# Attention scores in four groups of 32 contraction rows, with two masked key copies, all issued together

## The edit

Before, bank j got one product of 64 contraction rows (four heads) by 512 columns (four masked copies of 128 keys), issued one by one among other work. After, bank j gets two products of 32 rows (two heads) by 256 columns (two masked copies), one from each half of the channels, and all eight are issued in one call. So a bank holds other heads than before, and the places where the head counts are translated. The setup host array and the mask have two columns in place of four.

```diff
--- before.py
+++ after.py
@@ -49,6 +49,13 @@
 assert NTILE >= T + E - 1
 
 
+def head_of(j, m):
+    return m // 2 * (NH // C) + 2 * j + m % 2
+
+
+PLACE = {head_of(j, m): 4 * j + m for j in range(BANKS) for m in range(4)}
+
+
 def build(nc, x, consts, w_in, b_qk, b_v, w_out, b_out, r_w, r_b, w1, w2, out):
     ctx = ExitStack()
     with ctx:
@@ -70,7 +77,7 @@
         part = sb("part", [P, 1])
         rank_i = sb("rank_i", [P, E], I32)
         rank = sb("rank", [P, E])
-        heads4 = sb("heads4", [P, 4])
+        heads2 = sb("heads2", [P, 2])
         eps = sb("eps", [P, 4])
         power = sb("power", [P, 4])
         zero4 = sb("zero4", [P, 4])
@@ -157,7 +164,7 @@
         xg = xin[:, 0:SLOTS, 0:2, :]
         xn2 = xT1[:, :, :, :, :].rearrange("p u c r n -> p (u c r n)")[:, 0:SLOTS * 2 * D]\
             .rearrange("p (s t c) -> p s t c", s=SLOTS, t=2)
-        kT = onehot[:, :, :].rearrange("p e t -> p (e t)").rearrange("p (c m n) -> p c m n", c=C, m=8)[:, :, 0:4, :]
+        kT = onehot[:, :, :].rearrange("p e t -> p (e t)").rearrange("p (c m n) -> p c m n", c=C, m=8)[:, :, 0:2, :]
         probs = count[:, :, :].rearrange("p e t -> p (e t)").rearrange("p (n k) -> p n k", k=P)
         probsT = place[:, :, :].rearrange("p e t -> p (e t)").rearrange("p (n k) -> p n k", k=P)
 
@@ -270,7 +277,7 @@
                 sp.dma_start(r_b_s[r * E:(r + 1) * E, :], r_b.rearrange("(e a) -> e a", a=1)).then_inc(w_rout_in, 16)
             for u in range(2, U1):
                 load_x(u, u)
-            sp.dma_start(heads4[:, :], consts).then_inc(const_in, 16)
+            sp.dma_start(heads2[:, :], consts).then_inc(const_in, 16)
             sp.dma_start(b_qk_s[:, :], b_qk).then_inc(const_in, 16)
             sp.dma_start(w_in_s[:, :, :], w_in).then_inc(w_attn_in, 16)
             sp.dma_start(w_out_s[:, :, :], w_out).then_inc(w_attn_in, 16)
@@ -688,8 +695,8 @@
 
                 dve.wait_ge(k_psum, i + 1)
                 dve.scalar_tensor_tensor(
-                    kT[:, g, :, :], b_v_k[:, g * P:(g + 1) * P][:, None, :].broadcast_to([P, 4, P]),
-                    b_qk_s[:, C + g:C + g + 1], heads4[:, :, None].broadcast_to([P, 4, P]), ALU.add, ALU.mult)\
+                    kT[:, g, :, :], b_v_k[:, g * P:(g + 1) * P][:, None, :].broadcast_to([P, 2, P]),
+                    b_qk_s[:, C + g:C + g + 1], heads2[:, :, None].broadcast_to([P, 2, P]), ALU.add, ALU.mult)\
                     .then_inc(k_done, 1)
 
             def maxima(j, i):
@@ -850,7 +857,7 @@
                 for m in range(4):
                     last = act.activation(probs[:, 4 * j + m, :], probs[:, 4 * j + m, :], ACT.Exp, scale=-1.0,
                                           bias=nmax[:, 4 * j + m:4 * j + m + 1],
-                                          accum_out=psum[:, 4 * j + m:4 * j + m + 1])
+                                          accum_out=psum[:, head_of(j, m):head_of(j, m) + 1])
                 last.then_inc(exp_done, 1)
 
             act.wait_ge(bias_made, 1)
@@ -1018,7 +1025,7 @@
                     v_pair = v[:, pair, :, :].rearrange("p e m -> p (e m)")
                     last = pe.matmul(b_o[rows_h, pair // 4 * P:(pair // 4 + 1) * P],
                                      v_pair[:, h % 2 * 2 * DH:(h % 2 + 1) * 2 * DH],
-                                     probsT[:, h, :], start=(h % 2 == 0), stop=(h % 2 == 1))
+                                     probsT[:, PLACE[h], :], start=(h % 2 == 0), stop=(h % 2 == 1))
                 last.then_inc(o_psum, 1)
 
             def project(i):
@@ -1056,17 +1063,21 @@
                     pe.wait_ge(att_done, i)
                 projected(b_o, 0, q_psum)
 
-            def scores(j, i):
+            def scores(i):
 
                 pe.wait_ge(q_done, i + 1)
-                pe.wait_ge(k_done, i * C + 1 + j // 2)
+                pe.wait_ge(k_done, i * C + C)
 
                 if not isinstance(i, int) or i:
                     pe.wait_ge(pt_dve, i * (BANKS - 1))
                     pe.wait_ge(pt_act, i)
-                half = slice(j % 2 * P // 2, (j % 2 + 1) * P // 2)
-                pe.matmul(bank[j][:, :], qT[half, j // 2, :], kT[half, j // 2, :, :].rearrange("p m n -> p (m n)"),
-                          start=True, stop=True).then_inc(s_psum, 1)
+                for c in range(C):
+                    for j in range(BANKS):
+                        two = slice(j * 2 * DH, (j + 1) * 2 * DH)
+                        last = pe.matmul(bank[j][:, c * 2 * P:(c + 1) * 2 * P], qT[two, c, :],
+                                         kT[two, c, :, :].rearrange("p m n -> p (m n)"), start=True, stop=True)
+                        if c == C - 1:
+                            last.then_inc(s_psum, 1)
 
             def turn_probs(j, i):
                 pe.wait_ge(exp_done, i * BANKS + j + 1)
@@ -1102,11 +1113,8 @@
 
             pe.wait_ge(idx_done, 2)
             pe.wait_ge(ones_set, 1)
-            scores(0, 0)
-            scores(1, 0)
-            scores(2, 0)
+            scores(0)
             turn_x(0, 0, False)
-            scores(3, 0)
             hidden(0, 0, 0)
             turn_probs(0, 0)
             turn_x(1, 1, True)
@@ -1134,15 +1142,11 @@
                 hidden(1, n + 1, i)
                 queries(i, True)
                 outputs(1, n + 1, True)
-                scores(0, i)
+                scores(i)
                 turn_x(2, n + 2, True)
                 if last:
                     hidden(2, n + 2, i)
-                scores(1, i)
-                if last:
                     outputs(2, n + 2, True)
-                scores(2, i)
-                scores(3, i)
                 turn_probs(0, i)
                 if not last:
                     hidden(2, n + 2, i)
@@ -1180,7 +1184,7 @@
     w2[HID, :, :D] = np.asarray(L0_ffn_bias2)
     w2[:HID, :, D] = np.asarray(L0_ffn_bias1).T
 
-    consts = np.arange(P)[:, None] // DH % 4 == np.arange(4)[None, :]
+    consts = np.arange(P)[:, None] // DH % 2 == np.arange(2)[None, :]
     arrays = {
         "x": np.asarray(L0_attn_x),
         "consts": consts.astype(np.float32),
```

## The computation

```python
xn = layernorm(x)                                  # x: 4 x 2048 x 256
xi = xn.reshape(4, 4, 512, 256)[:, :, 0::4, :]      # 16 segments of 128 tokens
q, k, v = split(xi @ w_in.T + b_in)                 # 16 heads of 16
p = softmax(where(causal, q @ k.T / 4, -1e9))
attention = (p @ v) @ w_out.T + b_out               # put back at every fourth token, zeros elsewhere
e = argmax(xn @ router_w.T + router_b)              # one of 32 experts per token
y = relu(relu(xn @ w1[e] + b1[e]) @ w2[e] + b2[e])  # 256 -> 64 -> 256
out = x + attention + y
```

## The kernel as it stood

| what | before |
| --- | --- |
| timed runs, median (lowest to highest) | 467.08 us (463.65 to 468.43), 3 runs |
| profiled execution, first to last instruction | 463.9 us |
| mean granted TensorE clock | 0.861 of full |
| busy: PE, PEld | 337.2 us (73%), 232.3 us (50%) |
| busy: DVE | 305.3 us (66%) |
| busy: POOL | 268.7 us (58%) |
| busy: ACT | 233.4 us (50%) |

### Profiler output for the unedited kernel

One profiled execution on the slowest core, in us unless ns is written; L12 is line 12 of the kernel. 1 busy time (PEld: TensorE's weight loads), 2 busy tenths in 40 slices (PEclk: granted clock), 3 DMA queues, 4 the chain that ended last, 5 costly groups with the idle time before them and its releaser, 6 DMA issues.

```text
span 463.9 us, 10144 instructions
## 1 busy us (share of the span) xinstructions
PE 337.2 (73%) x2550; PEld 232.3 (50%) x2550; DVE 305.3 (66%) x1079; ACT 233.4 (50%) x803; POOL 268.7 (58%) x409
## 2 busy tenths in 40 slices
PE   0596670534486979898799887989889898898750
PEld 0464450412245655665557556566566664656430
DVE  5368969689764386685767857758677485775510
ACT  3676870023271375574656636647457374663510
POOL 6365540076546666667666766666776666665420
PEclk9958886555558899999989999999999899997955
DMA  7898868011024353343433534435344354343055
GB/s 242 310 307 300 311 258 212 10 31 51 0 68 133 96 135 118 112 126 120 128 108 107 146 104 135 136 102 160 108 131 127 93 148 119 83 100 69 2 87 94
DMA packets 47099, 60.59 MB, mean 131 GB/s; under 512 B 8382, under 2 KB 39464, under 8 KB 46893
## 3 DMA queue, kind: packets, MB, share of 16 engines
q1 hardware_dynamic: 35790, 37.24, 25.4%
q0 software_dynamic: 11296, 23.20, 20.3%
HBM read 26.65 MB, written 23.13 MB: 107 GB/s over the span
## 4 chain that ended last, share of the span: by engine, by line
POOL 24%; issue 23%; DMA 16%; DVE 14%; PE 14%; SPq 2%; POOLq 2%; ACT 1%; DVEq 0%; ACTq 0%
POOL xin L427 12%; POOL out L457 8%; DMA xin<-rows,gcol 5%; DMA xin<-in_x 4%; DMA xa<-xTa 4%; DMA rows<-xin 3%; PE bank L995 3%; DVE count L704 2%; PE bank L1068 2%; PE bank L1027 2%; PE bank L1043 2%; DVE xT L642 1%; PE bank L985 1%; DVE at_slot L618 1%; DVE yb L651 1%
## 5 line engine op out<-in xcount | busy, mean ns | idle before, releaser
L457 POOL DMA_INDIRECT out<-yb,scol x96 | 97.6, 1017 | 78.3 <-issue 56.5
L427 POOL DMA_INDIRECT xin<-rows,gcol x96 | 94.9, 989 | 29.8 <-issue 29.2
L851 ACT ACTIVATE count<-count,nmax 128x128 f32<-128x128 f32 x256 | 99.0, 388 | 9.8 <-DVE nmax L704 9.7
L704 DVE CUSTOM_DVE_ANT_0 count<-bank,causal 128x128 f32<-128x128 f32 x256 | 56.9, 287 | 24.7 <-PE bank L1068 23.5
L642 DVE TENSOR_SCALAR xT<-xin 128x256 f32<-128x256 f32 x96 | 38.2, 438 | 51.8 <-DMA xin<-rows,gcol 51.5
L1068 PE MATMUL bank<-onehot,qT 64*128 64x512 f32 x128 | 52.2, 656 | 3.1 <-DVE onehot L690 2.6
L1074 PE MATMUL bank<-ident,count 128*128 128x128 f32 x256 | 41.7, 287 | 13.6 <-ACT count L851 13.3
L995 PE MATMUL bank<-w_now,hT 65*128 65x256 f32 x192 | 50.7, 387 | 0.8 <-DVE hT L670 0.8
L825 ACT ACTIVATE xT<-bank 128x512 f32<-128x512 f32 x48 | 28.7, 597 | 44.7 <-PE bank L974 39.8
L851 ACT ACTIVATION_READ_ACCUMULATOR count<-count,nmax 128x1 f32 x256 | 47.8, 187 | 0.0
L832 ACT ACTIVATE hT<-bank,w_now 64x128 f32<-64x128 f32 x64 | 23.3, 364 | 47.6 <-PE bank L985 47.2
(11 more groups left out here) (120 smaller groups left out, 556.1 us busy)
## 6 DMA issues: line engine op xcount, KB each, us to landing
rows<-xin SPq DMA_DIRECT2D x16, 516.0 KB, 4.6
xin<-in_x SPq DMA_DIRECT2D x16, 512.0 KB, 5.3
w_now<-w_s SPq DMA_DIRECT2D x96, 65.3 KB
w_now<-w_s SPq DMA_DIRECT2D x96, 64.0 KB
w_s<-in_w SPq DMA_DIRECT2D x1, 2088.1 KB
w_s<-in_w SPq DMA_DIRECT2D x1, 2048.0 KB
xa<-xTa SPq DMA_DIRECT2D x16, 128.0 KB
out<-att POOLq DMA_DIRECT2D x1, 1920.0 KB, 14.4
```

The costliest lines, as they stand in the source:

```text
L427: pool.indirect_dma_start(out=xg[:, s, t, :], out_offset=None, in_=rows[:, :], in_offset=bass.IndirectOffsetOnAxis(ap=gcol[:, s, t:t + 1], ...
L457: pool.indirect_dma_start(out=out_rows[:, :], out_offset=bass.IndirectOffsetOnAxis(ap=scol[:, s, t:t + 1], axis=0), in_=yb[:, s, t, :], in ...
L704: last = dve.tensor_tensor_reduce(probs[:, h, :], bank[j][:, m * P:(m + 1) * P], causal[:, :], 1.0, HIGH, ALU.add, ALU.min, nmax[:, h:h + 1])
L851: last = act.activation(probs[:, 4 * j + m, :], probs[:, 4 * j + m, :], ACT.Exp, scale=-1.0, bias=nmax[:, 4 * j + m:4 * j + m + 1], accum_ ...
```

## Timing with the edit

The kernel now needs 1.2% less time.

The changed kernel takes 462.2 us (median of 20 runs, 457.82 to 468.07), the kernel before 468.33 us in the 20 runs beside it, of which the three told with its profile are part. The ratio is 0.9876, with a 95% interval of 0.9846 to 0.9906: 1.2% faster, or 5.8 us. The kernels of the experiments stood beside further runs of the kernel before (468.52 us for the first four, 467.57 us for the last two).

The account below looks back on a forecast made before the run. The prediction took GpSimd's indirect transfers to set the loop's pace; 1 to 2 us from small waits, 1 us at the first segment and about 0.5 us at the end summed to 3 us, so 464.0 us, range 459 to 470.

Parts of the forecast that it names:

- GpSimd sets the pace: In the changed loop, GpSimd's four indirect transfers of about 1.0 us per pair of expert tiles bound each 6.2 to 6.5 us step.
- The faster score products: Four overlapping 32-row groups on TensorE: a segment's scores take 1.2 to 1.5 us, some 1.6 us less TensorE time per segment.
- The third transposition: The third transposition of x on TensorE now queues behind all scores: about 0.3 us later.
- Small waits, 1 to 2 us: GpSimd's scatters that wait for a pair's sum, 19.9 us in 11 cases, give back 1 to 2 us of small waits.
- The first segment, 1 us: At the first segment the fourth score product delays the first hidden layer; the change was to gain 1 us there.
- The end, 0.5 us from the exponentials: At the program's end, where the exponentials were said to set the pace, about 0.5 us gained.
- The way to slower, no overlap of the 32-row products: Scores take 4.7 us in one block, third pair about 3 us late in 14 segments: about 505 us; slower by over 1% 0.14.

## Looking back

### Why the prediction was right, and which term was too small

The forecast was 464.0 us, about 3 us less, in the range 459 to 470; measured were 462.2 us and a ratio of 0.9876 (0.9846 to 0.9906), about 5.8 us less. The time lies in the range, but the outcome, faster by over 1%, had been given a chance of 0.27, and within 1% 0.59. Two pieces of luck brought the number close: two of the three terms of the sum did not come, while the third was too small; and the forecast started from 467.08 us, 1.25 us below the median of the later runs of the same kernel.

**The main cause.** GpSimd issues a scatter of each pair of expert tiles as soon as VectorE has written the pair's sum, and the masked key copies stand ahead of the third pair's sum in VectorE's order. With two copies in place of four they take 0.88 us instead of 1.40, and the third sums are late by less: 2.06 us in all in place of 3.88. In the changed kernel with four copies put back alone the time was 466.53 us (ratio 0.997); with four copies put back but behind that sum it was 461.54 us (0.9896). So, beside the new score products, it is not the amount of VectorE work that costs, but where it stands. The short copies are not the cause alone: in the kernel before, with nothing but its copies shortened, the time was 464.63 us (0.9966). By the ratios each half of the change alone gave about a quarter of the gain, and only the two together the whole.

**GpSimd sets the pace: right.** The prediction read this from scatters that wait only for "issue". The step of 6.24 us is the same before and after, and 21.6 us less busy time on TensorE (337.2 to 315.6) moved the time by only 5.8 us.

**The faster score products: sized well, but worth little by themselves.** The estimate was 1.2 to 1.5 us per segment, the trace has 1.15 us in place of 3.07. The third transposition, put at 0.3 us later, starts 1.07 us behind the first score in place of 1.02. With the fast products and long key copies the ratio is 0.997, an interval that holds 1. TensorE turned the time into a new wait for the first exponentials, 2.29 us in the segment shown, and the granted clock fell to 0.50 behind it. That wait was not foreseen.

**Small waits, 1 to 2 us: the term that was too small.** The prediction saw that the key copies stand just before the last sum of a segment, and put them at about 0.7 us less; they are 0.52 us less per segment in the trace. But it valued them only as part of the small waits. From the first scatter to the last segment GpSimd's steps took 3.17 us less in the two profiles, and putting the copies back alone cost 466.53 - 462.2 = 4.3 us. Before, the third scatter is late in 8 of the first 15 segments, by 0.1 to 1.0 us each, and no step up to the last segment is under 6.17 us, so nothing makes up for a late one.

**The first segment, 1 us: wrong.** The first scatter starts 0.67 us earlier, and 0.59 us of that was there at the first index copy, ahead of the change. So the start brought 0.08 us. The first output product, 1.03 us long before, took 1.91 us after, as TensorE was still at its low clock (0.50 from 135 to 138 us).

**The end, 0.5 us from the exponentials: wrong path.** The last scatters and the two transfers of the attention output, POOL of the changed kernel:

```profile
433.46 0.98 POOL L464 DMA_INDIRECT out<-yb,scol  x1 [0.30 <-issue]
437.21 2.34 POOL L479 DMA_DIRECT2D out<-att  x1 [2.76 <-issue]
443.13 0.91 POOL L481 DMA_DIRECT2D out<-att  x1 [3.57 <-DVE att L690]
```

The transfer of the first 15 segments waits for the last scatter to land (437.21) and then lands 14.5 us after its issue. In all eight profiles the last instruction comes 24.0 us after the start of the last scatter, while the last segment's transfer is issued 9.7 to 11.7 us after it. The later it was issued, the sooner it landed: 9.5 us after the earliest issue, 7.5 us after the latest. So a start 2 us later moved nothing, and the exponentials, which decide when that transfer starts, are off the path, though the profile's chain of the work that ended last runs through them. The last segment did save 2.56 us between the two profiles, but that is no effect of the scores: the kernel before with only two key copies written, its scores unchanged, took 8.46 us for these steps as well. In the profile of before TensorE ran at half clock there, from 424 to 431 us. Of the other seven profiles only that of the new products at the old places has long last steps, 10.66 us, with TensorE at half clock in them from 429 us on; in the other six, 8.3 to 8.6 us, the clock stayed up until the last pair's product was done. How often that happens in either kernel, one profile of each cannot say.

**The way to slower, no overlap of the 32-row products:** it did not come; sixteen records take 1.15 us.

**What stays open.** Short copies alone, without the fast products, gave 0.9966 (0.9926 to 1.0006), fast products with the new order but long copies 0.997, both 0.9876. The two add to less than the whole, but the intervals are too wide to say that they need each other. The segment with long copies shows a way in which they could: a longer wait on TensorE, then a key product of 1.92 us at the low clock (1.16 us at full clock), then the copies. Nor do the profiles account for the whole gain: of the 6.4 us between them 3.17 lie in the steps, 1.82 of these at the third scatters, and 2.56 in the last segment. And what the third scatters of the segments lost over GpSimd's step comes from one profile of each kernel: 3.88 us before, 2.06 us after, 6.15 us with the four copies put back, 1.69 us with them behind the sum. With the copies alone shortened it was 1.76 us, but the first scatters of the segments lost 3.48 us there. Three of them, 2.6 us together, stand behind waits of VectorE for a gather, of 1.70 to 3.18 us, and an output product at the low clock; why the gathers came late was not tried.

### What to carry to other kernels

When one engine works at a fixed step, ask of each instruction that gets shorter which of that engine's inputs stands behind it in program order; half a microsecond ahead of an input that is just in time was worth 4.3 us here, though only together with 1.9 us less on the busiest engine. Undo each part of a change by itself, and also try each part by itself: the two can give different answers. To move such an instruction behind that input can give as much as making it shorter. What sets the end of a program shows in the distance that stays the same in every profile, not only in the chain that one profile prints.

### What the runs showed of the hardware

Products in different row groups, each group writing its own bank here, overlapped fully: four records of one group of 32 rows took 1.12 us, 12 records of three groups 1.15 us, and 16 records of four groups 1.15 us; two groups of 64 rows took 1.99 us for eight records of twice the columns. Less work on TensorE went with a lower clock: behind a wait of 2.29 us the granted clock fell to 0.50, the mean over the program was 0.829 in place of 0.861, and with idle products in the wait it was 0.859.
